# A recurrent step with the new cell ahead of the output gate's scaling, and a write-back spread over three engines

**Trace summary.** The page is one execution under the profiler, slowest core; times in us unless marked ns, Lnnn a source line. Parts: engine busy times, 40 slices in busy tenths (PEclk is TensorE's granted clock), DMA queues, the critical chain, the costliest instruction groups (busy, mean ns, idle before and its releaser), DMA issues. The chain is left out here.

```text
span 4544.8 us, 82058 instructions
## 1 busy us (share of the span) xinstructions
PE 3503.7 (77%) x24355; PEld 2132.5 (47%) x24355; DVE 2782.9 (61%) x10800; ACT 2075.5 (46%) x5218; POOL 1733.6 (38%) x2184
## 2 busy tenths in 40 slices
PE   3999996666666639999986977559937798875994
PEld 1333333444444423333344766447726565543663
DVE  5777765555555566777758768722257677762444
ACT  1777773322222225777742356424437554441231
POOL 3555530000000003333366337845545535544444
PEclk7999995555555558999998988779969999987997
DMA  4444428700000014444300022135442000002444
GB/s 131 127 126 126 126 86 335 300 0 0 0 0 0 0 31 126 123 122 119 88 6 2 1 76 80 54 111 153 144 136 93 10 7 20 20 18 84 133 132 160
DMA packets 235820, 386.93 MB, mean 85 GB/s; under 512 B 25344, under 2 KB 157568, under 8 KB 227136
## 3 DMA queue, kind: packets, MB, share of 16 engines
q1 hardware_dynamic: 217152, 345.83, 23.8%
q0 software_dynamic: 18432, 38.31, 2.4%
HBM read 210.70 MB, written 173.34 MB: 85 GB/s over the span
## 5 line engine op out<-in xcount | busy, mean ns | idle before, releaser
L1482 DVE CUSTOM_DVE_ANT_0 mha_seen<-mha_score,mha_mask 128x512 f32<-128x512 f32 x1024 | 683.4, 688 | 381.1 <-PE mha_score L1245 374.9
L1386 ACT ACTIVATE mha_prob<-mha_turned 128x512 f32<-128x512 f32 x1024 | 587.5, 602 | 308.8 <-PE mha_turned L1259 301.0
L1638 PE MATMUL lstm_gates<-lstm_h_part,lstm_w_part 128*128 128x16 f16 x4608 | 278.7, 179 | 327.3 <-DVE lstm_h_part L1853 323.9
L1245 PE MATMUL mha_score<-mha_k_rows,mha_q_rows 96*128 96x512 bf16 x1024 | 401.1, 394 | 58.6 <-DMA mha_k_rows<-split_rows 38.6
L3202 POOL DMA_INDIRECT expert_rows<-expert_y,expert_target x320 | 306.5, 958 | 359.2 <-DVE expert_y L3348 150.9
L1638 PEld LDWEIGHTS lstm_gates<-lstm_h_part,lstm_w_part 128*128 128x128 f16 x4608 | 216.8, 107 | 481.1 <-DVE lstm_h_part L1853 474.9
L1259 PE MATMUL mha_turned<-mha_q_rows,mha_k_rows 99*128 99x512 bf16 x1024 | 391.3, 383 | 7.4 <-ACT mha_turned L1370 6.4
L1585 POOL TENSOR_TENSOR core_mid<-lstm_hist,lstm_per_unit 128x128 f32 x64 | 29.4, 459 | 887.3 <-DVE lstm_hist L1854 887.3
L1725 ACT ACTIVATE lstm_act<-lstm_gates 128x48 f32<-128x48 f32 x512 | 107.5, 210 | 429.9 <-PE lstm_gates L1638 429.9
L1258 PE MATMUL mha_turned<-mha_maskT,core_ident_bf 128*128 128x512 bf16 x768 | 295.6, 385 | 0.5 <-ACT mha_prob L1386 0.3
L3240 PEld LDWEIGHTS expert_out_ps<-expert_w,expert_hid 128*128 128x128 f32 (+1 forms) x2240 | 262.4, 191 | 38.7 <-issue 33.0
(11 more groups left out here) (558 smaller groups left out, 8804.1 us busy)
## 6 DMA issues: line engine op xcount, KB each, us to landing
routed_rows<-lstm_blank SPq DMA_DIRECT2D x66, 1056.0 KB, 26.8
gat_adj_raw<-adj SPq DMA_DIRECT2D x32, 1024.0 KB, 5.4
mha_q_rows<-split_rows SPq DMA_DIRECT2D x64, 384.0 KB, 4.0
mha_k_rows<-split_rows SPq DMA_DIRECT2D x64, 384.0 KB, 5.0
expert_x<-routed_rows SPq DMA_DIRECT2D x80, 264.0 KB, 2.8
expert_w<-weights SPq DMA_DIRECT2D x80, 256.0 KB, 3.6
core_params<-adj SPq DMA_DIRECT2D x16, 1024.0 KB, 5.7
combine_pair<-expert_rows SPq DMA_DIRECT2D x32, 512.0 KB, 5.0
```

The lines of the kernel that those rows point to most:

```text
L1245: pe.matmul(score[n % 2][:, :], rows[0][s][0:ROWS, h, t * P:(t + 1) * P], rows[1][s][0:ROWS, h, :], start=True, stop=True).then_inc(S["sco ...
L1386: act.activation(prob[:, n % RING, :], turned[n % 3][:, :], ACT.Exp, scale=-1.0).then_inc(S["prob_ready"], 1)
L1482: dve.tensor_tensor_reduce(seen[n % 2][:, :], score[n % 2][:, :], mask[1 - s][:, t, :], 1.0, 3e38, ALU.add, ALU.min, low[g][:, t, j:j + 1] ...
L1638: return pe.matmul(out, w[:, g * P:(g + 1) * P], h_part[:, part, :], start=False, stop=stop, skip_group_check=True)
```

**Timings so far.**

| what | value |
|---|---|
| median of 3 runs | 4541.5 us (4541.03 to 4544.44) |
| profiled execution, its own time | 4546.61 us |
| its span | 4544.8 us, 82058 instructions |
| busy: PE, DVE, ACT, POOL | 77%, 61%, 46%, 38% |
| new cell L1850, starts of the 512 | 723.7 to 1620.7 us |
| tanh of the cell L1730 | 215 ns mean, x512 |
| `outT` L1747 | median 722 ns, x16 |
| four transposes L1706 of one sequence | 1.09 us |
| VectorE's end of the stage, its last statistics | 1667.72 us + 0.38 us |
| ScalarE copies of 128x512 f32 out of PSUM in other stages (L1362) | 580 ns mean |
| four bn_stats L1926 of one sequence, four bn_aggr L1929 | 0.86 us, 0.38 us |

**Task.**

```python
def step(carry, xp):
    h, c = carry
    gates = xp + h @ W_hh.T
    i, f, g, o = jnp.split(gates, 4, axis=-1)
    c = sigmoid(f) * c + sigmoid(i) * tanh(g)
    h = sigmoid(o) * tanh(c)
    return ((h, c), h)
...
logits = jnp.einsum('bth,lh->btl', lstm_out, W_lin) + b_lin
g = argmax(logits, axis=-1)[..., None]
w = g * lstm_out
inc = jnp.cumsum(w, axis=1)
prefix, suffix = inc - w, inc[:, -1:, :] - inc
return 2.0 * lstm_out + prefix * fw_att + suffix * bw_att
```

**Patch.** In a step, VectorE computed the products, then the scaled output gate, then the new cell. Now it computes the products, the new cell, then the scaled output gate, which has a semaphore of its own that VectorE waits for before it forms h. In the write-back VectorE added the turned rows from PSUM to `x_res`. Now ScalarE copies them to one of four buffers in SBUF (`xn`, 128x512), GpSimd adds these to `x_res`, and VectorE takes statistics only; TensorE's PSUM buffer is free after ScalarE's copy.

```diff
@@ GpSimd, behind its loop over the steps
+            for b in range(B):
+                pool.wait_ge(S["back_taken"], b + 1)
+                pool.tensor_tensor(core.x_res[:, b], xn[b % 4][:, :, :], core.x_res[:, b], ALU.add).then_inc(S["added"], 1)
@@ TensorE, write-back
                 if b >= 2:
-                    pe.wait_ge(S["added"], b - 1)
+                    pe.wait_ge(S["back_taken"], b - 1)
@@ ScalarE, write-back
+            def take_back(b):
+
+                act.wait_ge(S["out_in_psum"], b + 1)
+                if b >= 4:
+                    act.wait_ge(S["added"], b - 3)
+                act.copy(flat(xn[b % 4][:, :, :]), tpose[b % 2][:, :]).then_inc(S["back_taken"], 1)
+
...
                 act.activation(outT[b % 2][:, :].rearrange("p (k t) -> p k t", t=BLOCK), h_blocks[:, :, b, :], ACT.Identity,
                                bias=behind[:, b:b + 1]).then_inc(S["out_ready"], 1)
+                if b:
+                    take_back(b - 1)
+            take_back(B - 1)
@@ VectorE, one step
-                dve.wait_ge(S["og_ready"], g + 1)
-                dve.tensor_scalar(out_gate[:, :], act5[:, 0, :], 1.0, h_scale[:, :], ALU.add, ALU.mult)
                 dve.wait_ge(S["prod_done"], g + 1)
                 dve.scalar_tensor_tensor(act5[:, 4, :], prod[:, 1, :], 0.5, prod[:, 0, :], ALU.mult, ALU.add)\
                     .then_inc(S["c_ready"], 1)
+                dve.wait_ge(S["og_ready"], g + 1)
+                dve.tensor_scalar(out_gate[:, :], act5[:, 0, :], 1.0, h_scale[:, :], ALU.add, ALU.mult).then_inc(S["og_scaled"], 1)
+                dve.wait_ge(S["og_scaled"], g + 1)
                 dve.wait_ge(S["tc_ready"], g + 1)
@@ VectorE, write-back
-            def add(b):
-                dve.wait_ge(S["out_in_psum"], b + 1)
-                dve.tensor_tensor(core.x_res[:, b], tpose[b % 2][:, :].rearrange("p (t d) -> p t d", t=T), core.x_res[:, b], ALU.add)\
-                    .then_inc(S["added"], 1)
-
...
             for b in range(B):
-                add(b)
-                if b:
-                    stats(b - 1)
-            stats(B - 1)
+                stats(b)
```

More of the change, by code:

```diff
@@ L1555, in lstm_stage @@
                  "hi_ready", "low_ready", "h_full", "gates_done", "og_done", "tanh_ready", "og_ready", "widest_found", "widest_moved",
-                 "prod_done", "c_ready", "tc_ready", "hist_saved", "logits_done", "labelled", "bias_cut", "bias_moved",
-                 "behind_set", "out_ready", "out_in_psum", "added", "stat_chain", "bias_set", "unit_set", "blank_set", "blanked", "pad_set"]
+                 "prod_done", "c_ready", "og_scaled", "tc_ready", "hist_saved", "logits_done", "labelled", "bias_cut", "bias_moved",
+                 "behind_set", "out_ready", "out_in_psum", "back_taken", "added", "stat_chain", "bias_set", "unit_set", "blank_set", "blanked", "pad_set"]
         S = {n: m.sem(n) for n in names}
```

**Effect.** Run time went up by 0.56%.

The changed kernel takes 4567.8 us (median) against 4543.4 us for the kernel before (8 runs, the first three among them), a ratio of 1.0056 (95% interval 1.0045 to 1.0067): 24.4 us slower. The profiled execution spans 4563.2 us.

What follows compares the result with a forecast made beforehand. It took the steps' dependent ring through TensorE, ScalarE and VectorE, and VectorE's write-back, to set the end. Steps 10 us plus write-back net 5 us, together 15 us saved, gave 4526.5 us, range 4518 to 4537 us.

Steps and rivals of the forecast that it cites:

- the cell is held by the scaling: In each step on VectorE: without the scaling ahead of it, the cell should start at 0.225 us, some 0.02 us earlier.
- the whole 0.02 us for the tanh and h: In each step: the tanh and h move earlier with the cell, 512 x 0.02 = 10 us saved.
- stays hidden by 0.1 us: Before h: the scaled gate's semaphore is seen at 0.58 us, while h would start at 0.68 us.
- The prediction's own way to a slower kernel: Before h: extra wait for the scaled gate comes last, 0.03 us per step; 4552 us, slower by over 0.2% chance 0.07.
- net 5 us: Write-back: GpSimd's add sets the pace at about 1.3 us against VectorE's 1.71 us; 6 us saved, about 1.2 us given back.
- the longer way of one sequence: End of the write-back: the last sequence's copy and slower add give back about 1.2 us.

**Why the prediction was wrong.**

The main cause of the 24 us: the new wait for the scaled output gate is written ahead of the wait for the tanh of the cell, so the built program carries the early wait in the multiplication that forms h and puts the late one into a wait instruction of its own in front of it. h then starts 0.10 us after the tanh ends instead of 0.03 us, 0.07 us in each of 512 dependent steps. The trace has the two parts: the wait instruction starts 0.036 us after the tanh ends, and h 0.066 us after that. With only these two waits exchanged the changed kernel takes 4531.05 us instead of 4567.8 us (the kernel before took 4543.8 us beside the one and 4543.4 us beside the other): 36.7 us, and 512 x 0.071 = 36.4 us (h at 0.997 and 0.926 us after the tanh of the gates).

The Trainium skill, "Perfetto Trace Analysis", section "Per-engine timelines", describes what would do this: an instruction of VectorE is decoded first and then waits in a queue, while an instruction that the sequencer handles alone is waited for by the sequencer, which fetches and decodes the next one only behind it. That the wait instruction costs 0.07 us on the late semaphore and nothing on the early one agrees with this; the decoding itself is in no trace here. The same page, section "Identifying Dependency Chains", says that an instruction which waits for several engines can get EventSemaphore instructions in front of it for the further conditions. Here h waits for ScalarE and for VectorE itself, and the trace has 512 wait instructions more.

Point by point:

- The prediction said that the cell is held by the scaling that enters VectorE just ahead of it, and that it would start 0.02 us earlier with the scaling behind it. It did: 0.491 us before, 0.471 us after, counted from the tanh of the gates.
- It took over the whole 0.02 us for the tanh and h, 10 us in 512 steps. That term was too large. The cell ahead of the scaling takes 174 ns where it took 168 ns (medians), and the tanh starts only 0.011 us earlier. With the waits exchanged a step is 0.015 us shorter (1.738 against 1.753 us), and the steps 7.4 us (889.6 against 897.0 us). Why the cell takes longer was not tried.
- The step that failed is the price of the new wait ahead of h, which the sum put at nothing because the scaled gate "stays hidden by 0.1 us". The scaled gate did stay hidden: the scaling ended 0.55 us after the products' start, as forecast, and 0.10 us before the tanh of the cell ended. But the sum counted only when the semaphore of the scaled gate comes, and not that a second wait makes a wait instruction, here on the late semaphore. That cost 0.07 us per step, 36.7 us in all. In the kernel before with only this extra wait added, the scaling ends 0.3 us before the tanh does, and the kernel takes 4581.07 us, 37.3 us more than the 4543.8 us of the kernel before on the same chip. With the same wait on the other side of the wait for the tanh it takes 4545.58 us, no difference from the kernel before (ratio 1.0003, 0.9993 to 1.0013).
- The prediction's own way to a slower kernel had the extra wait as its culprit and 0.03 us per step as its size (4552 us), by the scaled gate coming last. It named the right wait for the wrong reason: the gate did not come last; h started 0.059 us later than before (0.997 against 0.938 us), twice that size.
- The write-back was predicted as net 5 us. It is 6.9 us in the traces (31.6 to 24.7 us), and the kernel that has it alone takes 4534.18 us, 9.6 us under the 4543.8 us of the kernel before on the same chip, with an interval of 0.13% to 0.32%, 6 to 15 us. The adds of GpSimd take 1.28 us each but start every 1.23 us, since the next one begins before the last is over; 1.3 us had been taken, and 6 us saved over 15 sequences, where the starts give 15 x (1.71 - 1.23) = 7.2 us. The rest of the miss is what the longer way of one sequence gives back, 0.3 us and not 1.2 us. The first add starts 0.7 us later after the bias (2.9 against 2.2 us), but from the start of the last add to the next stage it is 3.4 us against 3.8 us: before, VectorE had the statistics of two sequences left behind its last add, now it has those of one.

The sum by the traces: steps +29.1 us, write-back -6.9 us, together +22.2 us, against +24.4 us between the medians. (The two traced executions themselves differ by 18.4 us, since what follows the write-back was 4.0 us shorter in the changed one, where neither edit reaches.) Without the extra distance behind the tanh, the change as a whole is a gain of 0.28% (ratio 0.9972, 0.9961 to 0.9982), 12.8 us under the 4543.8 us of the kernel before on the same chip, near the 15 us that had been forecast. That nearness is in part luck, as the steps give 7.4 us in the traces where 10 had been forecast, and the write-back 6.9 us where 5 had been.

Not settled: whether the new order in the steps, with its waits exchanged, is worth anything beside the write-back. The two kernels with the new write-back, 4531.05 us with it and 4534.18 us without, have overlapping intervals; only the traces' 6.3 us in the steps (889.6 against 895.9 us) speak for it.

**What to carry to other kernels.**

Where an instruction on a dependent chain needs two semaphores, look in the built program at which wait the instruction carries and which one became an instruction of its own; let the late one be carried (here: write its wait first) and the early one stand apart. Moving an operation off the chain can need a wait that the old order did without, so price the wait as well as the operation: 0.07 us is nothing in one place and 36 us in 512 steps. When the profile shows an instruction that starts late behind a releaser that is over, compare that distance with the same pair before the change: 0.10 against 0.03 us was the only sign of it in the timelines here.

**What the runs showed that was not expected.**

- A wait instruction that is already satisfied when the engine comes to it costs nothing that can be measured (4545.58 us against 4543.8 us, ratio 1.0003), while the same number of instructions with the late semaphore in the standing wait costs 37.3 us.
- The profile puts all of VectorE's idle time ahead of h down to the tanh as the releaser (0.21 us in one step of the changed kernel, less than the 0.28 us before the change), so the idle time alone does not show the 0.07 us. The end of the tanh set against the start of h does.
- Early has a margin. In the changed kernel with the waits exchanged the wait instruction starts 0.066 us before the tanh ends and h 0.097 us after it. As h followed the wait instruction by 0.066 us where nothing else held it, an estimate from these two is that only about 0.03 us is spare: a scaled gate that much later would begin to delay h.
- The cell's operation, of the same shape in all kernels, takes 166 to 168 ns (median) in the four kernels with the scaling ahead of it and 174 ns in the two with the scaling behind it. What makes the difference was not tried.
